# Products of the identity in TensorE's waits of a four-layer cross-attention kernel

### Which function is being tuned?

```python
def attention(h, c, mask, scale):
    q, k, v = heads(h @ wq + bq), heads(c @ wk + bk), heads(c @ wv + bv)
    return merge(softmax(mask(q @ k.T * scale)) @ v) @ wo + bo

def mlp(h):
    return gelu(h @ w1 + b1) @ w2 + b2

# L0, and L3 with its own weights: 16 heads of 32
y = attention(x, concat(ctx, x), mask, 1 / 32) + x
x = mlp(rms(y) * w) + x
# L1: twice 16 heads of 128, with one bias key and value
x = x + attention(layernorm(x), concat(ctx, bias), None, 128 ** -0.5)   # twice
x = x + mlp(layernorm(x))
# L2: 16 heads of 32
x = x + attention(layernorm(x), ctx, mask, 32 ** -0.5)
x = x + mlp(layernorm(x))
```

### What does the change do?

A new item "warm" issues products of the 128 x 128 identity with itself into the bank of the transposes (T_B), which is overwritten before anybody reads it. Fourteen stand ahead of everything on TensorE, four ahead of the transposes of h at boundaries 0 to 4, twelve at boundary 7, none at 5 and 6, three behind the transposes of h at each of the eight boundaries, and four ahead of each chunk's first transposes in L2 and L3, except the first chunk. Ahead of a group TensorE waits until the bank's last transposes have been copied out.

```diff
     def boundary(i, between=(), behind=()):
 
-        put(("add", i), ("layernorm", i), *between, ("turn_h", i), *behind, ("resid", i + 1))
+        put(("add", i), ("layernorm", i), *between, ("warm", "norm", i), ("turn_h", i), ("warm", "h", i), *behind, ("resid", i + 1))
...
-    put(("load", ("q", 0)))
+    put(("warm", "start", 0), ("load", ("q", 0)))
...
+WARM = {("start", 0): 14, ("norm", 7): 12, **{("norm", i): 4 for i in (0, 1, 2, 3, 4)}, **{("h", i): 3 for i in range(8)}}
+WARM_CHUNK = 4
...
+            def warm_up(bank, count):
+
+                for _ in range(count):
+                    pe.matmul(bank[:, 0:P], ident[:], ident[:], start=True, stop=True)
...
                     bank_free(tq_free, Q_USERS, item, 1, 1)
+                if t == 0 and c > 0 and OF[g].name != "L0":
+                    warm_up(T_B, WARM_CHUNK)
                 pe.wait_ge(s_prob, SCORE[g, c] + L.nh)
...
+            def warm(item, where, i):
+
+                if where != "start":
+                    old = [u for u in T_USERS if PLAN.index(u) < PLAN.index(item)][-1]
+                    pe.wait_ge(*tq_free(old, 0))
+                warm_up(T_B, WARM.get((where, i), 0))
...
+                elif item[0] == "warm":
+                    warm(item, *item[1:])
```

### What did one profiled run look like?

One profiled execution on the slowest core, in us unless ns is written; L12 is line 12 of the kernel. 1 busy time (PEld: TensorE's weight loads), 2 busy tenths in 40 slices (PEclk: granted clock), 3 DMA queues, 4 the chain that ended last, 5 costly groups with the idle time before them and its releaser, 6 DMA issues.

```text
span 547.5 us, 8826 instructions; the slowest of 8 cores (543.8 to 547.5 us)
## 1 busy us (share of the span) xinstructions
PE 502.3 (92%) x3224; PEld 427.6 (78%) x3224; DVE 309.8 (57%) x681; ACT 294.4 (54%) x634; POOL 14.5 (3%) x33
## 2 busy tenths in 40 slices
PE   3799998989989999999999999898988998988697
PEld 3577777868879899888999999787756887755595
DVE  2656823765565657744656567376455374575263
ACT  2447734664565656735565556365365464466261
POOL 0000000010000000010000000000000100000000
PEclk9989898999999999999999999999769998978799
DMA  8997037991511909380544539589920189620000
GB/s 242 280 315 237 0 127 224 255 304 49 181 51 22 280 7 269 117 248 1 148 159 133 176 103 280 172 210 332 239 82 2 43 261 299 203 75 1 2 1 18
DMA packets 24281, 84.19 MB, mean 154 GB/s; under 512 B 3088, under 2 KB 3968, under 8 KB 24240
## 3 DMA queue, kind: packets, MB, share of 16 engines
q1 hardware_dynamic: 22976, 81.17, 48.6%
q0 software_dynamic: 976, 2.08, 1.9%
q10 hardware_dynamic: 288, 0.37, 0.2%
HBM read 83.37 MB, written 0.23 MB: 153 GB/s over the span
## 4 chain that ended last, share of the span: by engine, by line
PE 60%; issue 26%; DVE 5%; ACT 5%; DMA 2%; SPq 1%; POOL 0%; POOLq 0%
PE bank L544 12%; PE bank L546 12%; PE bank L545 11%; PE bank L675 9%; PE bank L586 5%; PE bank L602 4%; PE bank L619 3%; PE bank L632 3%; DVE wsp L865 2%; DMA raw<-weights 2%; ACT prob L784 1%; ACT wsp L725 1%; ACT L721 1%; PE bank L640 1%; DVE prob L934 1%
## 5 line engine op out<-in xcount | busy, mean ns | idle before, releaser
L865 DVE TENSOR_TENSOR wsp<-raw,wsp 128x1024 fp32r<-128x1024 f32 x98 | 117.3, 1223 | 36.1 <-ACT wsp L725 35.9
L725 ACT ACTIVATE wsp<-raw 128x1024 fp32r<-128x1024 f32 x98 | 100.2, 1056 | 15.1 <-PE bank L546 12.7
L544 PE MATMUL bank<-ctx,wsp 128*128 128x376 f32 (+1 forms) x176 | 65.2, 370 | 2.6 <-DVE wsp L865 2.6
L675 PEld LDWEIGHTS bank<-hT,raw 128*128 128x128 f32 x512 | 63.3, 204 | 4.6 <-issue 3.7
L675 PE MATMUL bank<-hT,raw 128*128 128x112 f32 x512 | 63.7, 288 | 3.1 <-ACT hT L726 3.1
L545 PE MATMUL bank<-ctx,wsp 128*128 128x376 f32 (+1 forms) x176 | 61.5, 349 | 0.0
L546 PE MATMUL bank<-ctx,wsp 128*128 128x376 f32 (+1 forms) x176 | 61.4, 349 | 0.0
L544 PE MATMUL bank<-wsp,ctx 128*128 128x512 f32 (+3 forms) x140 | 57.6, 412 | 0.2 <-DVE wsp L865 0.2
L586 PE MATMUL bank<-hT,raw 128*128 128x112 f32 x352 | 46.8, 297 | 10.9 <-DMA hT<-x_t 8.2
L546 PE MATMUL bank<-wsp,ctx 128*128 128x512 f32 (+3 forms) x140 | 55.7, 398 | 0.0
L545 PE MATMUL bank<-wsp,ctx 128*128 128x512 f32 (+3 forms) x140 | 55.6, 397 | 0.0
(11 more groups left out here) (88 smaller groups left out, 734.6 us busy)
## 6 DMA issues: line engine op xcount, KB each, us to landing
raw<-weights SPq DMA_DIRECT2D x152, 512.0 KB, 7.7
brow<-bias_rows POOLq DMA_DIRECT2D x9, 224.0 KB, 7.6
raw<-ctx_t SPq DMA_DIRECT2D x2, 375.0 KB, 9.1
hT<-x_t ACTq DMA_DIRECT2D x1, 224.0 KB, 7.3
x<-x_rows SPq DMA_DIRECT2D x1, 224.0 KB, 13.0
out<-x SPq DMA_DIRECT2D x1, 224.0 KB, 2.4
mask_i<-mask_int SPq DMA_DIRECT2D x1, 164.1 KB, 12.3
vec<-vectors ACTq DMA_DIRECT2D x1, 138.0 KB, 8.4
```

Source lines behind the costliest of these rows:

```text
L544: pe.matmul(out, lhs(HI), rhs(HI), start=start, stop=False)
L675: last = pe.matmul(b[:, c * LQ:(c + 1) * LQ], w[:, k, c * P:(c + 1) * P], hT[:, k, :], start=k == H_ORDER[0], stop=k == H_ORDER[-1])
L725: return act.activation(dst, src, ACT.Copy, scale=scale)
L865: return dve.tensor_tensor(dst, src, hi.bitcast(F32), ALU.subtract)
```

### How fast was the old version?

| | |
|---|---|
| time, median of 3 runs | 551.43 us (550.58 to 551.54) |
| the profiled execution's own time | 549.31 us |
| span of its slowest core (core 5) | 547.5 us |
| TensorE matmuls busy | 502.3 us, 92% |
| VectorE, ScalarE busy | 309.8 us (57%), 294.4 us (54%) |
| chain that ended last | PE 60%, issue 26%, DVE 5%, ACT 5%, DMA 2% |

### What was expected?

The prediction took TensorE, busy for 92% of the span of the core that ends last, as the bound, with its pace and short waits open to change. It summed 551.4 - 6.5 + 1.5 = 546.4 us, range 541.5 to 551.0 us.

### What happened to the run time?

Run time went down by 1.6%.

| | before | after |
|---|---|---|
| time | 551.31 us (median of 4, 550.58 to 551.54) | 542.14 and 542.57 us |
| ratio, 95% interval | | 0.9844 [0.9822, 0.9867] |
| profiled execution | 549.31 us | 542.57 us |
| span of the slowest core | 547.5 us, core 5 | 540.8 us, core 2 |
| TensorE matmuls busy | 502.3 us | 510.5 us |

The kernel became 1.6% faster, 551.31 x 0.0156 = 8.6 us; 0.9844 x 551.31 gives 542.7 us. Two further runs of the kernel after (556.40 and 601.14 us) are left out, and on the chip of the first four experiments so are cores 0 to 3 in every run and cores 4 to 7 in one run of before (583.70 us), since the cores of one die, or of both, had a lower clock there. The profiled execution of before was a quick one, so the two traces hold 6.7 us of the difference.

The account below looks back on a forecast made before the run.

Parts of the forecast that it names:

- the late stretches: Lower-clock stretches after short matmuls and waits: 2.16 us for L2's probabilities, 3.34 us for the last norm; TensorE then at 0.50.
- The size of a product: One full-speed identity product on TensorE was put at 0.12 us: four take 0.5 us, three 0.35 us, twelve 1.4 us.
- The recovered clock: Of 41 us at the lower clock outside L0's third and fifth slice, 17 us were expected to return to full speed.
- The 48 us: Time the core that ends last spent at the lower clock, from its mean granted clock of 0.956 over 547.5 us.
- The price: Time saved per microsecond returned to full clock: 0.26 to 0.5 us, taken as 0.38 us, saving 6.5 us.
- the cost: Products with almost no wait, such as L2's and L3's middle chunk and three after each turn of h: 1.5 us.
- The start: The first fourteen products, 1.6 to 3.3 us, stand in the wait for the first inputs.
- The strongest way to a slower kernel: Too few products leave or shift the dip and delay softmax's transposes, six times 0.5 us: about 553 us; slower 0.08.

Follow-up runs that it names:

- the first four experiments: Against the kernel before: only chunk groups, only boundary groups, only the start's products, or 8 streamed columns; mean spans 541.6, 540.8, 546.9, 554.2 us against 545.3 us.

### Why was the prediction right, and which term was off?

**The direction and the mechanism were right.** The prediction said that TensorE's own clock was the loss, that products in its waits would hold the clock up, and that the late stretches would pay. The main cause of the 8.6 us (551.3 to 542.7 us) is that: over eight cores the time at the lower clock behind the first layer boundary fell from 35.3 to 7.3 us, and the parts with a dip in L2, in L3 and behind the last norm became 1.9, 2.3 and 2.6 us shorter. With every group in place but 8 streamed columns instead of 128 in each product, that time was 59.7 us, against 37.6 us for the kernel before on the same four cores of its chip, and the mean span of the four comparable cores was 554.2 us, against 545.3 us for the kernel before beside it. So the streamed work does it, not the added waits, the order or the weight loads. The Trainium skill, "TensorE: Matmul & The Clock Gate", Part 1, says that the array has two levels, 1.2 and 2.4 GHz, and that activity lifts the lower one; the granted clocks of 0.50 and 1.00 and these runs agree.

**The size of a product was wrong, by a factor of two.** It was taken as 3.72 us / 32 = 0.12 us from a row that counts 32 matmuls. Each fp32 product is recorded as two, so that row held 16 products. Four measured 1.16 us (0.5 was said), twelve 2.84 us (1.4 was said), fourteen 5.1 us, most of it at half pace (up to 3.3 was said).

**The recovered clock was undersized.** The prediction reasoned that four products fill only a fifth of a 2.16 us wait and let 17 us return to full speed. They fill half, and behind the first boundary 28.0 us returned. (The 48 us that the prediction counted on the slowest core leave out 4.6 us of its first query, where the clock is not on record.) That the two errors hang together is borne out by the kernel with transposes in place of products: four took 0.66 us, near the 0.5 us that was said, and 15.0 us returned (35.3 to 20.3 us), near the 17 us. It is not proven, since transposes and products may not count alike.

**The price was set too high.** 0.38 us for each microsecond back at full clock was forecast. The parts that became shorter gave 8.3 us in the two traces (1.2 + 0.3 + 1.9 + 2.3 + 2.6), which is 8.3 / 28.0 = 0.30 us, near the 0.26 us that two cores of the kernel before had shown. So 6.5 us was booked as the saving and 8.3 us came, as one factor was too low and the other too high: that the product came out this near is partly luck.

**Of the cost, half is shown.** 1.5 us was put against the gain for places without a wait. The one that the traces show clearly is the boundary ahead of L2's MLP, where three products (0.85 us) stand before values that nothing held up: that part grew from 30.4 to 31.1 us, also with the boundary groups alone. In L2 the 2.16 us wait for the probabilities turned into 1.16 us of products and 0.98 us of wait, which costs nothing. The part before the first boundary grew by 1.0 us, but two kernels alike up to that boundary, the boundary groups alone and the change without its start, took 86.1 and 87.2 us on their chips, so that 1 us there is scatter. What groups cost inside parts that became shorter on the whole is not separated.

**The start was rightly given nothing.** Its fourteen products alone made the mean span of the four comparable cores 546.9 us, against 545.3 us before, and the change without them took 542.6 us, as with them. The first keys wait for VectorE's split of the weights (3.75 us of idle ahead of them on the slowest core after the change), however fast the query ends.

**The strongest way to a slower kernel did not come, but exists.** A group too light to lift the clock, standing ahead of transposes, is what the 8-column kernel built, and it lost 8.9 us. The sum came out at 546.4 us, 3.7 us too slow, and the measured 542.7 us lies inside the range of 541.5 to 551.0 us, 1.2 us from its fast end. Of the 3.7 us, 1.6 us are visible in the traces (6.6 us gained on the mean core, 5.0 us forecast); most of the rest is that the profiled execution of before was itself 2.0 us quicker than the median.

### What carries over to other kernels?

Read the granted clock stage by stage before hunting waits: a stage of short matmuls that waits on a softmax chain can run at half speed while TensorE reads as full, and streaming work in those waits was nearly free here, 8.6 us for 94 products. Size the filler by the time it takes in its own wait, from a row of the same instruction whose records are counted against the source. Put none where something real could go (0.7 us at one boundary) or where another engine sets the pace (the start). Make it of wide products: those of 8 columns filled nearly the same time and made the kernel slower than no filler.

### What did the hardware show that was not expected?

- An fp32 product of 128 x 128 by 128 columns is recorded as two matmuls, 1.16 us for eight: the 94 products added 188 records (3224 to 3412). An fp32 transpose of the same size is recorded as one, 0.66 us for four, and 94 of them added 94.
- Products of 8 columns did harm: four of them took 1.88 us at the lower clock, TensorE read 4.00 busy of 4.00 us at 0.50, and the time at the lower level behind the first boundary was 59.7 us, against 37.6 us in the kernel before. At full clock twelve of them took 2.74 us, nearly the 2.84 us of twelve with 128 columns, and did not keep the clock up: busy time as the profile shows it does not tell what holds the clock. Why the kernel is slower than before, and not level with it, was not tried.
- The first matmuls of every core ran at half pace, one every 0.21 us, although the views read 1.00 there, as the clock's record begins only with its first change.
- Transposes hold the clock too, at least in part: behind the first boundary 20.3 us at the lower level with them, 35.3 us without. On three of the eight cores the first rise to full clock came at 4.5 to 5.3 us, when fourteen transposes were all that TensorE had run; on the other five it came in the first query, at 12.6 to 16.2 us. The Trainium skill, "TensorE: Matmul & The Clock Gate", Part 4, says that a transpose does not count as busy in the same way and that the full clock does not engage for it. By that rule alone the time would have stayed near 551.6 us; it was 545.1 us, and the measurement decides. As they streamed half of what the products did by the record, whether a column of theirs counts for less stays open.
